# Rows for the gathers stored batch by batch; expert output weights loaded in eight pieces between output stores; one low part and one last addition moved

**Trace summary.** The page is one execution under the profiler, slowest core; times in us unless marked ns, Lnnn a source line. Parts: engine busy times, 40 slices in busy tenths (PEclk is TensorE's granted clock), DMA queues, the critical chain, the costliest instruction groups (busy, mean ns, idle before and its releaser), DMA issues.

```text
span 769.2 us, 20357 instructions
## 1 busy us (share of the span) xinstructions
PE 669.3 (87%) x5144; PEld 461.9 (60%) x5206; DVE 575.1 (75%) x2375; ACT 508.7 (66%) x1202; POOL 465.6 (61%) x772
## 2 busy tenths in 40 slices
PE   1579999999999999999899999999986689899992
PEld 0345666655556665655566666656553378799881
DVE  4368888878888888788888888888994464766642
ACT  2447778777777777778777787887766525455652
POOL 4327666666667666666676666767656577754023
PEclk9589999999999999999999999999999789999997
DMA  8322222222222222222222222222220399212120
GB/s 235 97 55 58 66 69 63 65 62 66 56 56 61 65 63 63 66 61 63 56 55 68 60 65 65 68 60 58 70 56 15 87 122 236 57 42 75 43 83 21
DMA packets 68014, 54.83 MB, mean 71 GB/s; under 512 B 12256, under 2 KB 63200, under 8 KB 67936
## 3 DMA queue, kind: packets, MB, share of 16 engines
q1 hardware_dynamic: 63328, 48.88, 26.8%
q10 hardware_dynamic: 1872, 3.80, 1.8%
q0 software_dynamic: 2736, 1.35, 0.9%
HBM read 11.37 MB, written 9.08 MB: 27 GB/s over the span
## 4 chain that ended last, share of the span: by engine, by line
PE 48%; DVE 17%; issue 14%; ACT 5%; SPq 5%; DMA 4%; POOL 4%; DVEq 1%; POOLq 0%; ACTq 0%
PE ps_a L1389 7%; PE ps_o L1417 7%; PE ps_s L1404 7%; DVE ps_a L473 5%; PE ps_w L1336 4%; PE ps_s L1499 4%; PE ps_w L1329 3%; DVE ln_st L511 3%; PE ps_o L1422 3%; DVE neg_max L473 2%; DMA x_sb<-in_x 2%; ACT probs L1121 2%; PE ps_b L1432 2%; SPq L412 2%; SPq L413 2%
## 5 line engine op out<-in xcount | busy, mean ns | idle before, releaser
L1121 ACT ACTIVATE probs<-ps_s 128x512 f32<-128x512 f32 x384 | 230.2, 610 | 67.0 <-PE ps_s L1404 66.9
L473 DVE CUSTOM_DVE_ANT_0 ps_a<-ps_a,mask_sb 128x256 f32<-128x256 f32 x512 | 207.5, 447 | 71.3 <-PE ps_a L1389 59.8
L1389 PE MATMUL ps_a<-k_diag,qT 128*128 128x512 f32 x384 | 183.5, 479 | 21.0 <-DVE neg_max L473 20.7
L945 POOL TENSOR_SCALAR_AFFINE_SELECT probs<-probs 128x512 f32<-128x512 f32 x256 | 157.6, 640 | 71.5 <-ACT probs L1121 71.5
L1404 PE MATMUL ps_s<-q_diag,kT 128*128 128x512 f32 x384 | 186.2, 486 | 4.3 <-DMA q_diag<-negT 1.8
L955 POOL TENSOR_SCALAR_AFFINE_SELECT probs<-probs 128x512 f32<-128x512 f32 x128 | 81.7, 638 | 63.0 <-ACT probs L1121 59.8
L1389 PEld LDWEIGHTS ps_a<-k_diag,qT 128*128 128x128 f32 x384 | 75.4, 196 | 38.5 <-DVE neg_max L473 33.6
L1404 PEld LDWEIGHTS ps_s<-q_diag,kT 128*128 128x128 f32 x384 | 72.1, 188 | 36.2 <-issue 16.1
L465 DVE TENSOR_REDUCE neg_max<-ps_a 128x4 f32<-128x512 f32 x128 | 87.5, 684 | 5.5 <-PE ps_a L1389 4.7
L1417 PE MATMUL ps_o<-probs,v_aug 128*32 128x256 f32 x1024 | 81.8, 391 | 0.1
L960 POOL DMA_INDIRECT slot_tok<-tok_id,slot_i x64 | 63.9, 998 | 19.2 <-issue 18.9
(11 more groups left out here) (169 smaller groups left out, 1220.8 us busy)
## 6 DMA issues: line engine op xcount, KB each, us to landing
k_diag<-kT SPq DMA_DIRECT2D x256, 64.0 KB, 2.0
q_diag<-qT SPq DMA_DIRECT2D x192, 64.0 KB
x_dram<-x_sb SPq DMA_DIRECT2D x1, 4096.0 KB
out_x<-fin SPq DMA_DIRECT2D x16, 256.0 KB, 2.3
q_diag<-qT SPq DMA_DIRECT2D x64, 48.0 KB
w_sb<-in_w SPq DMA_DIRECT2D x8, 256.0 KB, 5.5
q_diag<-negT SPq DMA_DIRECT2D x64, 16.0 KB
slot_tok<-tok_id,slot_i POOLq DMA_INDIRECT x64
```

The costliest lines, as they stand in the source:

```text
L473: last = v.tensor_tensor_reduce(i, i, mask_sb[:, 1, 0:T], -1.0, -NEG, ALU.add, ALU.min, neg_max[:, 1, h:h + 1])
L945: last = gp.affine_select(out=d, in_=d, compare_op=ALU.is_ge, fill=zero, base=1 - a, pattern=[[0, HG], [3 - 2 * a, P]], channel_multiplier ...
L1121: s.activation(o, i, ACT.Exp, scale=SM_SCALE).then_inc(exp_done, 1)
L1389: mm(bank, q, keys, start=k > 0, stop=True).then_inc(sa_done, 1)
```

**Old kernel.**

| what | value |
|---|---|
| time, median of 3 runs | 769.36 us (768.62 to 769.76) |
| the profiled execution: its own time, its span | 770.97 us, 769.2 us |
| busy share of the span: PE, DVE, ACT, POOL | 87%, 75%, 66%, 61% |
| TensorE clock granted, mean (1 is full) | 0.965 |
| PE busy from 646 to 664 us | 14.38 of 18 us, clock 0.91 |
| PE busy from 664 to 728 us (quads, then tokens) | 62.70 of 64 us, clock 1.00 |
| PE busy from 728 to 754 us (experts) | 26.00 of 26 us, clock 1.00 |
| x1 store of 4 MB issued by SP | at 608.12 us, 0.41 us of issue |
| gathers on POOL: first and sixth of ten issued; median to landing | 690.81 and 697.77 us; 2.6 us |
| last scatter to the output issued | 759.57 us |

**Task.**

```python
x = x + layernorm(attention(layernorm(x)))          # this x is "x1" below
xf = layernorm(x).reshape(8192, 128)
eid  = argmax(softmax(xf @ router_w + router_b))    # 8 experts
rank = cumsum(onehot(eid))[token, eid] - 1
valid = rank < 160
buf[eid, rank] = xf[valid]                          # 8 x 160 rows
y    = relu(buf @ w1 + b1) @ w2 + b2                # per expert, hidden 512
yov  = relu(xf @ ow1 + ob1) @ ow2 + ob2             # for every token here
ffn  = where(valid, y[eid, rank], yov)
out  = x + layernorm(ffn)
```

**Modification.** SP stores x1 in the pipeline, one batch (128 KB) in each step, three batches behind, and GpSimd waits for all 32 stores. After the pipeline SP issues `b2` and four `w1`, and goes into the store loop; `w2` is loaded there, one expert (256 KB) after every second output store, and TensorE waits for the piece of the expert that it comes to. VectorE makes the low part of quad 3 in the pipeline's last steps instead of after the routing arithmetic, and each later low part one place sooner in the order. At the end the addition of part 4 comes before the read of tile 9.

```diff
+            def store_x1(b):
+                sp.wait_ge(x1_ready, b + 1)
+                sp.dma_start(x1_dram.rearrange("(n p) d -> p n d", p=P)[:, bass.ds(b * TT, TT), :],
+                             xs[:, bass.ds(b * TT, TT), :]).then_inc(x1_stored, 16)
...
                 if has(n + 2):
                     spread_k(n + 2, (par + 2) % RING, 1)
+                if has(n - 3):
+                    store_x1(n - 3)
...
-            sp.wait_ge(x1_ready, B)
-            sp.dma_start(x1_dram.rearrange("(n p) d -> p n d", p=P), xs).then_inc(x1_stored, 16)
-
             sp.wait_ge(lg_ready, B + CREDIT)
             sp.wait_ge(xn2T_kept, B + CREDIT)
-            sp.dma_start(w2_sb[:], w2.rearrange("e (m p) d -> p e m d", p=P)).then_inc(w2_in, 16)
             sp.dma_start(b2_sb[:], b2).then_inc(w2_in, 16)
-            for e in range(NW):
+            sp.dma_start(w1_sb[0][:], w1[0]).then_inc(w1_in[0], 16)
+            ot = out.rearrange("(n p) d -> p n d", p=P)
+            for e in range(1, NW):
                 sp.dma_start(w1_sb[e][:], w1[e]).then_inc(w1_in[e], 16)
-            ot = out.rearrange("(n p) d -> p n d", p=P)
             with sp.Fori(0, STEPS2 // 2) as k:
                 for par in range(2):
                     i = k * 2 + par
                     sp.wait_ge(over_step, OVER * (i + 1) + CREDIT)
                     sp.dma_start(ot[:, bass.ds(i * QUAD, QUAD), :], fin[par][:])\
                         .then_inc(out_stored[par], 16)
-
+                sp.dma_start(w2_sb[:, bass.ds(k, 1)], w2.rearrange("e (m p) d -> p e m d", p=P)[:, bass.ds(k, 1)])\
+                    .then_inc(w2_in, 16)
...
                     quad_low(2, 0)
+                    quad_low(3, 1)
...
-            with dve.Fori(0, STEPS2 // 2 - 2) as k2:
+            over_out(0, 0)
+            quad_low(4, 0)
+            over_out(0, 1)
+            with dve.Fori(1, STEPS2 // 2 - 2) as k2:
                 for par in range(2):
                     quad_low(k2 * 2 + par + 3, 1 - par)
                     over_out(k2, par)
...
             tiles_norm(5)
+            tiles_add(4)
             tile_read(9)
-            tiles_add(4)
             tiles_norm(6)
...
-            pool.wait_ge(x1_stored, 16)
+            pool.wait_ge(x1_stored, 16 * B)
...
-                if e == 0:
-                    pe.wait_ge(w2_in, 32)
+                pe.wait_ge(w2_in, 16 * (e + 2))
```

**Effect.** The edit saved 0.51% of the run time.

| what | before | after |
|---|---|---|
| median of 16 runs each, side by side | 770.27 us | 767.13 us (764.10 to 769.32) |
| ratio, after to before | | 0.9949 (95%: 0.9930 to 0.9969), 3.9 us |
| the profiled execution: its time, its span | 770.97, 769.2 us | 764.86, 763.1 us |
| VectorE's wait for the first output store | 9.8 us | none |
| output layers of quads 4 and 5 apart | 11.78 us | 6.33 us |

The kernel became faster by half a per cent. The forecast was 763.4 us (761.0 to 766.0); by the ratio, 769.36 us becomes 765.4 us, and the median measured was 767.13 us, above the range. The two profiled executions, though, are 6.1 us apart, about what the sum had. So two things want an answer: what gave the gain, and why two traces show 6.1 us where the runs show 3.9.

A forecast was written before the change was run, and what follows sets the result against it. After the last batch the prediction took the kernel as bound by TensorE's quads, except where SyncE's queue holds them up. Its terms, 5.45 + 1.0 + 0.3 - 0.5 - 0.3, about 6 us, gave 763.4 us, range 761.0 to 766.0.

The forecast's parts named there:

- the sum: Whole kernel: 5.45 + 1.0 + 0.3 - 0.5 - 0.3, a gain of about 6 us, to 763.4 us.
- the prediction's main step: After the last batch: with nothing queued ahead of b2, the first output store's stall goes, worth 5.45 us.
- The first term that was too large: Output layers on TensorE: 11.78 us apart across the stall against 6.33 us undisturbed, so removing it wins 5.45 us.
- The step that was wrong: Quad 3: its low part made earlier removes TensorE's 1.91 us wait, part is given back, net gain 1.0 us.
- The term that was far too small: SyncE's queue in the pipeline: the 32 x1 stores, under a microsecond each, in idle time, cost 0.3 us.
- The charge of 0.5 us for the gathers: Before the experts: GpSimd's gathers do not move, the eighth lands near 703 to 704 us, slack used up, 0.5 us lost.
- The earlier addition at the end: Kernel's end: the earlier addition lets the last scatter go perhaps 0.3 us sooner, an estimate.
- The way to the other side: Pipeline: x1 stores ahead of q's second half cost TensorE 0.25 us in 32 steps, 8 us, giving 771.4 us; slower 0.04.

**Why the prediction named the gain but put it too high.**

**The main cause of the gain: one output store that stood behind 6 MB in SyncE's queue.** The change was forecast to win about 6 us, of which 5.45 us by removing this stall; it won 3.9 us. In the kernel before, SyncE stored all of x1 (4 MB) and then issued w2 (2 MB) and b2. The two issues took 13.0 and 12.0 us, the first output store left 10.7 us after its data were ready, and VectorE stood 9.8 us before it could write that tile again. The changed kernel issues b2 in 0.35 us and its VectorE does not wait there at all; the output layers behind, 11.78 us apart across the stall before, are 6.33 us apart. Every timed kernel without the stall took 0.9923 to 0.9976 of the time of the kernel before; the one edited kernel that kept it took 1.0005. This was the prediction's main step, and as a mechanism it holds. The Trainium skill, page "DMA: Bandwidth & Descriptors", section "Queues, rings and completion order", says that SyncE has one row of rings on the DMA engines and that each ring is consumed in order; the trace agrees, in that the first store landed 6.9 us after its issue with the loads ahead of it, against a median of 2.3 us.

**Either half of the change to the queue is enough.** With x1 stored whole and only w2 in pieces, VectorE's wait was 0.7 us in one trace and 2.1 us in another, TensorE lost nothing by it (79.3 us from quad 3's output layer to the experts, as with the full change), and the ratio was 0.9976 (0.9974 for the full change on that chip). With x1 stored batch by batch and w2 whole, there was no wait and the ratio was 0.9946, on another chip. It took both transfers together to hold up TensorE.

**The first term that was too large: the stall was sized by one execution.** The prediction took 5.45 us, by which two output layers lay further apart in one trace, as what the stall costs. A second trace of the same kernel showed 8.29 - 6.33 = 1.96 us, and a kernel that differs from it only in the order of its low parts showed 6.29 us. SyncE's two issues took 25.0, 22.0 and 25.2 us in the three. Measured from quad 3's output layer to the experts the stall cost 5.7, 2.2 and 6.7 us over the 79.3 us of the changed kernel, 4.8 us on average. By the output layers the average is 4.6 us, 0.9 us under what the prediction took.

**The step that was wrong: 1.0 us for the low part of quad 3.** It was to take away a wait of 1.91 us on TensorE and give part back. It gave back all, as far as the traces tell. TensorE then waits 2.0 us at the fourth column group of the same hidden layer, for ScalarE, which itself waits for VectorE's statistics of quad 0, and the output layer behind that wait took 5.36 us instead of 3.73 us, in part at the lower clock level. The kernel before with this move alone needed 24.96 us from the first output layer to quad 3's, where without it it had needed 24.3 and 25.0 us. It took 1.0005 (0.9976 to 1.0034) of the time of the kernel before, an interval too wide to settle 1.0 us by itself. The wait went from one engine's result to another's.

**The term that was far too small: the clock where the pipeline runs out.** From the first scores to quad 3's output layer, the three traces with the old queue took 590.2 to 590.6 us; the three of the changed kernel took 591.4, 594.0 and 594.8 us, with a granted clock of 0.77, 0.72 and 0.67 between 575 and 605 us instead of 0.83 to 0.89. The prediction had charged 0.3 us there, for SyncE's work on the stores of x1, and nothing for the clock. In these traces, then, 4.8 us of stall and 0.2 us at the end were won and 2.9 us lost on average, 2.1 us over these stretches together; the timed gains in three comparisons are 2.0, 3.9 and 4.3 us (0.9974, 0.9949, 0.9944). Whether the stores of x1 in the pipeline bring this is not settled. For it: of eleven traces in all, the four with a clock of 0.77 or less are among the six that have these stores, and the five without them have 0.83 to 0.89. Against it: with none, one and two stores for each batch the ratios on one chip were 0.9923, 0.9944 and 0.9929, and the trace with two has a clock of 0.89 and 591.2 us. Whether the change makes the long stretches at the lower clock likelier, or these traces fell that way by chance, stays open. The Trainium skill, page "TensorE: Matmul & The Clock Gate", section "Part 1: The HAM clock gate", says that the same kernel has a different number of slow matmuls at its start from run to run. The traces agree: in the first 100 us the granted clock was 0.88 and 0.97 in two of the kernel before, and 0.90, 0.86 and 1.00 in three of the changed one.

**The small terms.** The charge of 0.5 us for the gathers did not arise: VectorE took the gathered rows at 704.08 us without a wait. The earlier addition at the end was put at 0.3 us; from the last expert matmul to the end it took 14.3 instead of 14.6 us. The way to the other side, 0.25 us lost in each of 32 steps to the x1 stores, did not show: steps 10 to 24 took 17.21 us on average in the kernel before and 17.20 us in the changed one.

**Why the two first traces agreed with the sum.** That was luck. The execution of the kernel before lay 0.7 us above its median (770.97 us, median 770.27), that of the changed kernel 2.3 us below its own (764.86 us, median 767.13). A second trace of each, on another chip, came out the other way round, 766.02 and 770.07 us. The level moved as well: beside the changed kernel the kernel before took 770.27 us, 0.9 us above the figure that the forecast started from, and the range, given in us, took no account of that; by the ratio alone the time would be 765.4 us, inside the range.

**What to carry to other kernels.**

A store that frees a buffer should not stand behind bulk transfers in the same queue: spread the bulk over the loop, and one of the two large transfers moved may be enough. What a wait on a DMA costs is a spread and not a number: here 2.0, 5.5 and 6.3 us in three traces. Where the forecast hangs on one such wait, take a second trace, or allow for less than half of it. Before a wait is counted as won, follow the next instructions of that engine to the next result that they need: if it comes from a chain that the change does not shorten, the wait only moves.

**What the runs showed of the hardware that was not expected.**

The granted clock of TensorE where its work thins out differs from execution to execution of one kernel: 0.67, 0.72 and 0.77 between 575 and 605 us in three traces of the changed kernel, 0.83 and 0.89 in two of the kernel before. Of all eleven traces, the three with 0.72 or less took 594.0 to 594.8 us from the first scores to quad 3's output layer, the others 590.2 to 591.5 us, so between one group and the other lie 2.5 to 4.6 us.

The issue of a DMA on SyncE is not a fixed cost: b2 (640 KB) took 0.35 us with neither of the large transfers ahead of it, 7.3 and 11.1 us behind the 4 MB of x1, 8.8 us behind w2, and 11.5 to 15.0 us behind both.
